# Ten matmuls that nothing reads in the lead of full attention

**Profile.** One profiled execution on the slowest core, in us unless ns is written; L12 is line 12 of the kernel. 1 busy time (PEld: TensorE's weight loads), 2 busy tenths in 40 slices (PEclk: granted clock), 3 DMA queues, 4 the chain that ended last, 5 costly groups with the idle time before them and its releaser, 6 DMA issues. The chain is left out here.

```text
span 702.7 us, 11131 instructions; the slowest of 8 cores (689.7 to 702.7 us)
## 1 busy us (share of the span) xinstructions
PE 572.9 (82%) x3918; PEld 366.1 (52%) x3918; DVE 461.8 (66%) x1061; ACT 373.4 (53%) x824; POOL 260.8 (37%) x350
## 2 busy tenths in 40 slices
PE   2757799989999996679988867748989998669497
PEld 2422233333333333457665756646867766547487
DVE  4427969988999517387887942463568889831722
ACT  1230158867888872157765555412466677464132
POOL 4005401432000000136774413643556777643443
PEclk9985559999999999699998898969999999898889
DMA  8077763371000041000003020000040000200000
GB/s 197 9 212 195 130 78 122 58 156 31 2 2 3 19 137 60 9 0 6 5 11 119 5 72 5 5 0 1 1 130 5 6 7 6 65 1 4 5 30 31
DMA packets 33947, 34.04 MB, mean 48 GB/s; under 512 B 13386, under 2 KB 27747, under 8 KB 33892
## 3 DMA queue, kind: packets, MB, share of 16 engines
q1 hardware_dynamic: 33042, 32.29, 18.4%
q10 hardware_dynamic: 850, 1.05, 0.9%
HBM read 24.81 MB, written 7.34 MB: 46 GB/s over the span
## 5 line engine op out<-in xcount | busy, mean ns | idle before, releaser
L950 DVE TENSOR_REDUCE fa_mx<-fa_pR 128x2 f32<-128x1024 f32 x128 | 154.7, 1224 | 25.4 <-PE fa_pR L782 23.9
L932 ACT ACTIVATE fa_P<-fa_pS 128x512 f32<-128x512 f32 x256 | 139.3, 597 | 46.1 <-PE fa_pS L812 40.1
L1782 POOL TENSOR_TENSOR la_pn<-la_pr,la_ri 128x512 f32<-128x512 f32 (+1 forms) x64 | 81.8, 1283 | 75.8 <-DVE la_ri L1903 74.7
L1403 PE MATMUL la_bank<-lw_wqkv,la_xT 128*128 128x512 f32 x288 | 83.2, 430 | 16.1 <-DVE la_xT L1932 14.2
L829 PE MATMUL fa_pO<-fa_P,fa_V 128*32 128x256 f32 x1024 | 85.5, 407 | 2.7 <-ACT fa_OT L914 1.9
L1633 ACT ACTIVATE la_pr<-la_sm,la_mn 128x256 f32<-128x256 f32 (+1 forms) x128 | 62.2, 488 | 39.9 <-DVE la_mn L1894 22.6
L1499 PE MATMUL la_bank<-la_hT,lw_w 128*128 128x512 f32 x264 | 72.5, 433 | 6.7 <-DVE la_hT L1989 6.7
L1403 PEld LDWEIGHTS la_bank<-lw_wqkv,la_xT 128*128 128x128 f32 x288 | 54.6, 201 | 31.2 <-DVE la_xT L1932 17.2
L1499 PEld LDWEIGHTS la_bank<-la_hT,lw_w 128*128 128x128 f32 x264 | 54.4, 211 | 21.0 <-DVE la_hT L1989 7.1
L1981 DVE SCALAR_TENSOR_TENSOR la_uF<-la_bank,lw_b,la_gl 128x512 f32<-128x512 f32 (+1 forms) x24 | 18.0, 749 | 54.9 <-PE la_bank L1499 40.8
L1449 PE MATMUL la_bank<-ident,la_pn 128*128 128x128 f32 x240 | 39.6, 286 | 16.2 <-POOL la_pn L1782 9.8
(11 more groups left out here) (201 smaller groups left out, 1034.4 us busy)
## 6 DMA issues: line engine op xcount, KB each, us to landing
parts_d<-pj_parts SPq DMA_DIRECT2D x8, 512.0 KB, 5.8
lw_stage<-in_L_ffn_wqkv SPq DMA_DIRECT2D x2, 1536.0 KB, 7.4
lw_stage<-in_L_ffn_w SPq DMA_DIRECT2D x4, 640.0 KB
lw_trig<-in_trig SPq DMA_DIRECT2D x2, 1024.0 KB, 8.5
fa_K<-parts_d SPq DMA_DIRECT2D x12, 128.0 KB, 4.1
fa_Q<-parts_d SPq DMA_DIRECT2D x12, 128.0 KB, 6.0
lw_stage<-in_L_ffn_w SPq DMA_DIRECT2D x2, 682.0 KB
pj_x<-in_L_attn_x SPq DMA_DIRECT2D x2, 512.0 KB, 9.0
```

The costliest lines, as they stand in the source:

```text
L932: nc.scalar.activation(Pr[:, t % 2, h, :], pS[:, i % T, :], ACT.Exp).then_inc(exped.sem, 1)
L950: nc.vector.tensor_reduce(mx[:, half, :, a, q, kh], row_slot(("row", j)), AX.X, ALU.max).then_inc(row_free, 1)
L1403: last = nc.tensor.matmul(to, x_part(n, x, k), wqkv[:, y, k, j * INNER:(j + 1) * INNER], start=(i == 0), stop=(i == len(products) - 1))
L1782: nc.gpsimd.tensor_tensor(pn[:, hp % 2, :, lo:], pr[:, hp % 2, :, lo:], inv, ALU.mult).then_inc(s["weighted"].sem, 1)
```

**Old kernel.**

| what | value |
|---|---|
| median of 3 runs | 702.93 us (701.97 to 729.17) |
| profiled execution | 704.89 us; span of its slowest core, core 2: 702.7 us |
| spans of cores 0 to 7 | 690.1, 694.7, 702.7, 692.9, 692.7, 689.7, 697.5, 692.3 us |
| mean granted clock, cores 0 to 7 | 0.908, 0.909, 0.903, 0.911, 0.914, 0.908, 0.907, 0.906 |
| core 2 busy | PE 572.9 us (82%), DVE 461.8 (66%), ACT 373.4 (53%), POOL 260.8 (37%) |
| lead of full attention, core 2 | row jobs from 55.4 us, first `scores` matmul at 85.0 us |

**Reference program.**

```python
h = _layernorm(x) * (1 + ca) + sa                 # x: 8 x 1024 x 256, one batch element per core
x = x + ga * attention(h)                         # full attention, 16 heads of 16, this case's stage
h = _layernorm(x) * (1 + cb) + sb
x = x + gb * layers(h)                            # 2 layers: windowed attention, 8 heads of 64, and a gated MLP

# attention: q, k rotated, over all 1024 tokens
scores = einsum('bhqd,bhkd->bhqk', q, k) / sqrt(16)
attn = softmax(scores)
out = einsum('bhqk,bhkd->bhqd', attn, v) @ wo.T
```

**Modification.** In pairs 7 to 11 of the lead, PE issues one more matmul behind each row job, ten in all. It multiplies the identity (128 x 128) with 160 columns of `w.wo`, float32, into bank `T - 1` = 2 of `pS`. Nothing waits for it or reads it; the first `scores` that use the bank overwrite it. Only the instruction stream of PE changes.

```diff
+    BUSY_FROM, BUSY_COLS = LEAD - 5, 160
...
+                def keep_busy():
+
+                    nc.tensor.matmul(pS[:, T - 1, 0:BUSY_COLS], ident[:], w.wo[:, 0, 0:BUSY_COLS], start=True,
+                                     stop=True)
+
                 for r in range(LEAD):
-                    row_pair(r)
+                    for part in range(2):
+                        row_half(r, part)
+                        if r >= BUSY_FROM:
+                            keep_busy()
                     if 1 <= r <= MOD_STEPS:
                         mod_rows(r - 1)
```

**Forecast.** VectorE was taken to pace the lead, and the slow clock to hold back attention on the slowest core. Sum: 702.9 - 7 (clock) + 0.7 (extra matmuls) = 696.6, taken as 696.5 us, range 693 to 702.

**After the run.** The edit cost 0.81% of the run time.

The changed kernel takes 709.14 us, median of 22 runs, against 702.70 for the kernel before: a ratio of 1.0081, 95% interval 1.0063 to 1.0099, so about 5.7 us slower (4.4 to 7.0). The medians are over all 22 executions of each kernel, the ratio only over those in which no die's cores ran long at a lower clock. The profiled execution's slowest core is core 6 with a span of 706.2 us.

What follows compares the result with a forecast made beforehand.

Steps and rivals of the forecast that it cites:

- a gain from the clock: Attention on the slowest core, core 2: TensorE's clock at 2.4 GHz from the start or soon after, saving 7 us.
- the lead's cost: End of the lead: ten extra matmuls put 0.5 to 1 us on the path, entered in the sum as 0.7.
- the matmul fits into TensorE's idle time: Lead's row jobs: about 0.6 us each, more than the 0.34 us idle, but partly covered by overlapped latency; 0.5 to 1 us.
- the lead also feeds a transfer that attention waits for: End of the lead: given as the reason why ten extra matmuls may put 0.5 to 1 us on the path.
- TensorE nearly gapless for the last 12 us of the lead: Lead's end: brings 2.4 GHz as attention starts, or soon after, on every core; the slowest core saves 7 us.
- slower rival: Lead: clock stays at 1.2 GHz although TensorE is busy, attention warms up as late as now; about 706 us, no separate chance.
- The value of a warm clock: Attention: a cold microsecond wastes 0.375, so core 2 loses about 7 us and core 5 about 2.5.
- strongest way to the slower side: Lead: clock stays at 1.2 GHz, ten matmuls cost about 0.3 us each, attention warms up late; about 706 us, no separate chance.

**Why the prediction was wrong.**

**The main cause is TensorE's own time in the lead.** Ten extra matmuls lengthen the stretch between the first row job and attention from 29.65 to 34.45 us on every core, 4.8 of the 5.7 us measured (interval 4.4 to 7.0). Such a shift of all cores delays the slowest one too. Before, VectorE set the pace, a row job every 1.13 us. Start to start, a row job takes TensorE 0.73 us and an extra matmul 0.83, so with the change TensorE sets it, at 1.55. The time follows the lead: 1.2 us more lead with five extra matmuls gave a ratio of 1.0008 (0.9975 to 1.0041), 2.1 us more with ten of 16 columns gave 1.0023 (0.9992 to 1.0055), and 15.2 us more with 24 gave 14.9 us, in one execution against a median.

Between the 696.5 us that were predicted and the 709.14 measured lie 12.6 us. Of these, 7 are a gain from the clock that did not come, and 4.1 are the lead's cost, taken at 0.7 and measured at 4.8. The remaining 1.5 belong to no step that the runs single out.

**Predicted: the matmul fits into TensorE's idle time and costs 0.5 to 1 us in all. Wrong: 4.8.** The term was mis-sized in three ways.
- The price of one was taken by columns alone, from a 256-column matmul whose weights are a single column: about 0.6 us. This one loads a 128 x 128 identity, twice, since its two instructions each load it. With 16 columns in place of 160 it still took 0.53 us of TensorE. The real price is 0.83, so the pricing by columns missed about 0.2 us of each.
- The room for it was taken too wide: part of a row job's 0.80 us was thought to be latency that the next matmul overlaps. Only 0.07 us was: 0.73 is spent before the next one starts. What is left of 1.13 us is 0.40, so an extra matmul of 0.83 overran it by 0.43.
- In the two pairs that also have a modulation step, 0.94 us more of TensorE, there was no room at all: 0.73 x 2 + 0.94 = 2.40 us is already longer than two jobs at VectorE's pace, 2.26.

The Trainium skill, page "TensorE: Matmul & The Clock Gate", table of its head, says that TensorE's queue can pull weight loads ahead of matmuls in flight. The runs show it at most in part here: the profile has the two loads of an extra matmul, 0.50 us, overlap its own 0.90 us, but with hardly a column to stream (16) the next row job still started only 0.53 us later.

**Predicted: the lead also feeds a transfer that attention waits for. Right, and the path has moved.** Before, attention started 7.8 us after the first turn of the maxima (the matmul that transposes them for the transfer), when their transfer landed; TensorE had been idle only 0.23 us for it. After, it starts 11.1 us after the turn, with no wait for the transfer: the row jobs behind the turn, each with its extra matmul, take longer than it. Of the 4.8 us, 1.5 lie ahead of the turn and 3.3 behind.

**Predicted: TensorE nearly gapless for the last 12 us of the lead brings the clock to 2.4 GHz by attention's start, worth up to 7 us on the slowest core. Wrong.** TensorE became gapless (14.00 of 14 us busy) and the granted clock stayed at 0.50 until 7 to 12 us into attention on every core, where it had been 7 to 19 before: the stretch from attention's start to its first turn of maxima took 15.0 us against 15.5, means of eight cores, and 15.7 against 15.4 in a second pair of traces. Busy time in the profile was taken for what raises the clock. The trace of before had the counterexample, which stood in the prediction as its slower rival: 11.6 of 12 us busy in the lead's first part, at 0.50 (window of core 2; length, PE, PEld, DVE, ACT, POOL, clock, DMA share, GB/s):

```profile
60.00:72.00 12.00, 11.62 (x31) 3.29 (x30) 11.11 (x10) 0.58 (x1) 10.06 (x6) 0.50 0.66 134
```

With the extra matmul behind all 24 row jobs the clock still stayed at 0.50 through 45 us. With ten of 512 columns it rose inside the lead on all eight cores. The Trainium skill, "TensorE: Matmul & The Clock Gate", section "What's actually happening", says that the throttled state is the default and that activity releases it. These runs agree in that the 512-column matmuls released it, if activity isn't read as the profile's busy share: 14.00 of 14 us busy left the clock at 0.50.

**The value of a warm clock was sized right for a single core, but is less for the kernel.** Three eighths of each cold microsecond were said to be lost: 7 us on the core that came up after 18.6 us, 2.5 on the one that took 6.6. With the 512-column matmuls attention started at 2.4 GHz and needed 12.1 us to its first turn of maxima on all cores. Those two cores had needed 18.9 and 14.2: 6.8 and 2.1 us more. But the 7 us belonged to one core of one trace: in a second trace of the kernel before no core needed over 16.9. The mean core loses only 3.3, and the lead of the kernel with 512 columns was 5.5 us longer than before.

**The prediction's strongest way to the slower side, that the clock stays down and the matmuls cost 0.3 us each, was what happened,** with 0.48 us each instead: 706 us was given, 709.14 measured.

Not explained: about 0.9 us between the lead's 4.8 and the ratio's 5.7, which is inside the interval. A wait for the third unit's maxima near 155 us, with a fall of the clock behind it, was longer in the first trace of the changed kernel than in that of the kernel before (stretch means 25.9 and 23.1 us), but a second trace of the kernel before had 25.7 (the changed kernel's 26.0). Whether the change has a share in it stays open.

**What to carry to other kernels.**

Filler put into an engine's idle time is priced by its start-to-start time, weight loads included, against the gap of the pace-setting engine at the same clock; here a float32 matmul on full 128 x 128 weights still took 0.53 us with only 16 columns. A busy share of 100% alone does not say whether TensorE's clock will come up: look in the trace for a stretch with the same mix of instructions and see what was granted there. And even where a warm-up works, what it costs ahead of the stage has to be under what the mean core loses cold, not what one unlucky core does.

**What was not expected of the hardware.**

TensorE at 100% busy in the profile held a granted clock of 0.50: 14.00 of 14 us in the changed kernel, and 9.9 to 10 of every 10 us through a 45 us lead with 24 extra matmuls. Longer matmuls of the same kind, 512 columns, took it to 1.00 at 72 to 78 us, and their own start-to-start time fell from 2.01 to 1.05 us.

The wait for one transfer of maxima, the third unit's, whose issue took the same 4.9 us on the queue in both kernels where it was looked at, differed from core to core and from execution to execution: absent on core 4 in the first trace of either kernel, and up to 5.1 us before and 5.6 us with the change.
